# Attention loop: the order of ScalarE's exponentials and copies, and of VectorE's subtraction for XTl

## The edit

In ScalarE's step the exponentials of tile n - 1 now stand ahead of the copy XTh of tile n + 1 and the normalised rows XA of tile n + 2. In VectorE's step the rest XTl is no longer made for tile n + 1 at the end of step n but for tile n in step n, behind the sums of tile n - 2. XTl of tile 0 is made ahead of the steps, as before.

```diff
@@ ScalarE
                 if live(n - 2):
                     weights(n - 2)
+                if live(n - 1):
+                    exps(n - 1)
                 if live(n + 1):
                     turned(n + 1)
                 if live(n + 2):
                     normed(n + 2)
-                if live(n - 1):
-                    exps(n - 1)
@@ VectorE
             def step(n):
                 if live(n - 2):
                     sums(n - 2)
+                if live(n) and later(n, 1):
+                    turned_rest(n)
                 if live(n - 4):
                     moments_of_x2(n - 4)
...
                 if live(n - 3):
                     x2(n - 3)
-                if live(n + 1):
-                    turned_rest(n + 1)
                 if isinstance(n, int) and n == 0:
                     dve.wait_ge(stat1_ready, NT)
                     norms(EPS_A, second, norm_a)
```

## The computation

```python
xn = x * rsqrt(mean(x * x) + EPS) * norm_w            # x: layer-normed rows
q, k, v = heads(xn @ Wq.T + bq), heads(xn @ Wk.T + bk), heads(xn @ Wv.T + bv)
scores = where(causal, -inf, einsum('bhqd,bhkd->bhqk', q, k) * hd ** -0.5)
out = einsum('bhqk,bhkd->bhqd', softmax(scores), v)
return xn + merged(out) @ Wo.T + bo
```

## The kernel as it stood

| | |
|---|---|
| median of 3 runs | 372.57 us (372.11 to 374.15) |
| the profiled execution's own time | 373.67 us |
| its span | 371.8 us |
| busy: PE, PEld | 271.3 us (73%), 227.7 us (61%) |
| busy: DVE, ACT, POOL | 256.9 us (69%), 192.5 us (52%), 259.1 us (70%) |
| chain that ended last, by engine | PE 38%, DVE 26%, ACT 12%, issue 11%, POOL 6%, DMA 3% |
| mean granted TensorE clock | 0.88 |

### Its profile

One profiled execution on the slowest core, in us unless ns is written; L12 is line 12 of the kernel. 1 busy time (PEld: TensorE's weight loads), 2 busy tenths in 40 slices (PEclk: granted clock), 3 DMA queues, 4 the chain that ended last, 5 costly groups with the idle time before them and its releaser, 6 DMA issues.

```text
span 371.8 us, 8020 instructions
## 1 busy us (share of the span) xinstructions
PE 271.3 (73%) x2529; PEld 227.7 (61%) x2529; DVE 256.9 (69%) x688; ACT 192.5 (52%) x395; POOL 259.1 (70%) x215
## 2 busy tenths in 40 slices
PE   0457697767899899898640011599999999999991
PEld 0334466646677677677420000489999898999991
DVE  3997556996888888889748777664757747474530
ACT  0566435235776776777634000256847557475650
POOL 6996359697888888885305960333989898988753
PEclk9988699996999999999975555569999989899998
DMA  8990000530010010010108130103272746825222
GB/s 246 373 381 15 1 1 2 209 132 0 30 56 28 28 56 28 28 56 30 59 29 254 56 113 0 31 28 143 25 259 30 255 104 196 251 45 197 30 28 28
DMA packets 24917, 35.91 MB, mean 97 GB/s; under 512 B 2112, under 2 KB 19520, under 8 KB 24768
## 3 DMA queue, kind: packets, MB, share of 16 engines
q1 hardware_dynamic: 21824, 31.45, 24.5%
q0 software_dynamic: 3072, 4.20, 6.6%
HBM read 29.35 MB, written 6.29 MB: 96 GB/s over the span
## 4 chain that ended last, share of the span: by engine, by line
PE 38%; DVE 26%; ACT 12%; issue 11%; POOL 6%; DMA 3%; DVEq 1%; ACTq 1%; SPq 0%; POOLq 0%
PE bank L1556 12%; PE bank L1548 9%; ACT Ebd L735 7%; PE bank L1503 4%; PE bank L1322 4%; DVE CTX L1144 3%; DVE X L1048 2%; DVE X L1052 2%; POOL X L552 2%; DMA X<-in_x 2%; ACT XA L701 2%; ACT X L726 2%; PE bank L1330 1%; DVE RES L925 1%; PE bank L1313 1%
## 5 line engine op out<-in xcount | busy, mean ns | idle before, releaser
L735 ACT ACTIVATE Ebd<-X 32x512 f32<-32x512 f32 x64 | 40.2, 628 | 9.4 <-DVE X L1052 8.8
L597 POOL TENSOR_TENSOR W2l<-V,W2h 128x1024 fp32r<-128x1024 f32 x16 | 42.1, 2632 | 1.0 <-ACT W2h L790 1.0
L627 POOL DMA_INDIRECT out<-CTX,IDX x16 | 32.9, 2053 | 13.3 <-DVE CTX L1270 11.2
L1548 PE MATMUL bank<-XETf,CTX 128*128 128x256 f32 x128 | 39.2, 389 | 0.0
L1556 PE MATMUL bank<-W2h,rounded 128*128 128x256 f32 x128 | 38.4, 300 | 0.4 <-POOL W2l L597 0.3
L1548 PE MATMUL bank<-rounded,W1h 128*128 128x256 f32 x128 | 38.3, 381 | 0.0
L552 POOL TENSOR_TENSOR X<-X,cf 128x1024 f32<-128x1024 f32 x16 | 38.1, 2383 | 0.0
L1556 PE MATMUL bank<-W2l,rounded 128*128 128x256 f32 x128 | 37.4, 292 | 0.0
L1556 PE MATMUL bank<-W2h,HMl 128*128 128x256 f32 x128 | 37.3, 292 | 0.0
L1256 DVE TENSOR_TENSOR HMl<-bank,rounded 128x512 fp32r<-128x512 f32 x32 | 21.9, 690 | 16.1 <-ACT rounded L801 15.6
L1396 PE MATMUL bank<-rounded,XTh 128*128 128x512 f32 (+1 forms) x128 | 31.1, 367 | 1.6 <-DVE X L1023 1.6
(11 more groups left out here) (211 smaller groups left out, 810.3 us busy)
## 6 DMA issues: line engine op xcount, KB each, us to landing
CTX<-in_w SPq DMA_DIRECT2D x16, 512.0 KB, 6.5
V<-in_w SPq DMA_DIRECT2D x8, 1024.0 KB, 5.4
CTX<-in_ctx SPq DMA_DIRECT2D x4, 1024.0 KB, 11.7
X<-in_x SPq DMA_DIRECT2D x4, 512.0 KB, 7.3
out<-RES SPq DMA_DIRECT2D x16, 128.0 KB, 1.7
x<-RES SPq DMA_DIRECT2D x16, 128.0 KB, 1.8
CTX<-in_b SPq DMA_DIRECT2D x1, 1024.0 KB, 8.9
V<-in_w_qkv SPq DMA_DIRECT2D x1, 768.0 KB, 13.1
```

The costliest lines, as they stand in the source:

```text
L597: nc.gpsimd.tensor_tensor(W2l[:, f, :], W2[:, j, f, :], W2h[:, f, :].bitcast(F32), ALU.subtract).then_inc(w2l_ready, 1)
L627: nc.gpsimd.indirect_dma_start(out[:, :], bass.IndirectOffsetOnAxis(ap=IDX[:, e, h:h + 1], axis=0), Y[:, j, h, :], None, compute_op=ALU.ad ...
L735: last = nc.scalar.activation(Ebd[own, :, b, :], ST[own, :, :], ACT.Copy)
L1548: last = nc.tensor.matmul(bank[f // 2][:, (f % 2) * CAP:(f % 2 + 1) * CAP], w[:, f * P:(f + 1) * P], x, start=k == 0, stop=k == len(passes ...
```

## On the chip

The kernel now needs 0.99% more time.

The change made the kernel slower: median 376.44 us (374.39 to 378.94, 4 runs) against 372.34 us (370.98 to 374.15, 4 runs), a ratio of 1.0099, 95% interval 1.0059 to 1.0138. The profiled execution took 376.56 us, with a span of 374.7 us.

A forecast was written before the change was run, and what follows sets the result against it. The prediction took the attention step to be bound by rings through ScalarE and VectorE, and through TensorE's projections. It summed 372.6 - 3.6 (steps) + 2.6 (start) = 371.6 us, range 368.7 to 374.0.

The forecast's parts named there:

- the start: Before the loop: XTl of tile 1 made behind the norms delays the first scores and shares; late start stays, 2 to 3 us.
- The step: Middle of the attention: 6.93 us falls to 6.6 us, 0.33 less, in some 11 steps, about 3.6 us saved.
- the ring over ScalarE: Attention step: weights, XTh, XA, exponentials, then Vector's sums, shares, transpose, weights; 6.93 us, to become 6.43 us by the change.
- the ring over the exponentials: Changed attention step: sums, XTl, Vector's subtraction of the maxima, exponentials, sums; put at 6.55 us.
- The other ring: Attention step: weights, exponentials, XTh, projections, copy of V, weights; claimed to be about as long, without a sum.
- The delay of the first scores: Start: projections of tile 1 can't finish before 77.5, so first scores and shares come some 2 us later.
- the low clock: Start: TensorE waits longer, so its granted clock probably falls to 0.50 (1.2 GHz) again, keeping the late start of 2 to 3 us.
- The end: Last steps of the attention: they have no XTh and gain nothing.
- The other side: Start: longer wait brings a longer spell at 1.2 GHz, costs 5 us, outweighs the loop, 374.0 us; chance of slower 0.14.

## Afterwards

### Why the prediction was wrong

The main cause of the 4 us (372.34 to 376.44 us, ratio 1.0099, interval 1.0059 to 1.0138) is the start: the change makes XTl of tile 1 (the rest that VectorE subtracts for the projections) behind the norms of the second half, and TensorE waits 3.4 us for it. This alone, put into the kernel before, gave a ratio of 1.0060 (1.0038 to 1.0082); with XTl of tiles 1 and 2 back in their old places the changed kernel stood at 1.0007 (0.9970 to 1.0045). What part XTl of tile 2 has in the difference stays open. What was to pay for the start, a shorter step, did not come: 1.0 us less was forecast and 4.1 more came, and 3.6 of these 5.1 us are the gain that the prediction counted for the steps.

- **The step (failed: "So I expect 6.6 us, 0.33 less, in some 11 steps: about 3.6 us saved").** The prediction took the step from two rings, closed chains of work that come back to their start one step later: one over ScalarE's exponentials and VectorE, one over TensorE's projections and ScalarE's copy of V. It missed a third. GpSimd's spread (it lays queries and keys out for the scores) follows Vector's transpose of queries and keys, GpSimd's residual (three instructions that add the normalised rows and the bias into RES) follows the spread, and while its first instruction ran, Vector's multiplication of the shares made hardly any headway: of the 0.69 us that it takes undisturbed, some 0.55 lay behind that instruction's end. It ended 0.54 to 0.56 us behind it in all eleven steps from tile 2 to tile 12 of both kernels, having taken 0.76 us before and 1.19 after. This ring was 6.94 us long in both. In the kernel before it nearly coincided with the ring over ScalarE: with the multiplication freed of GpSimd, by its factor (the reciprocals of the sums) put into PSUM, that kernel's step is 6.88 us. So shortening the ring over ScalarE alone could bring nothing, and what it freed came back as a longer multiplication. The eleven steps from tile 1 to tile 12 took 76.35 us before and 76.35 after.
- **The size of the ring over the exponentials (right).** The prediction had 6.55 us for the ring sums, subtraction of the maxima, exponentials, sums (its terms add up to 6.54). With the factor in PSUM the changed kernel's step was 6.48 us, eleven steps took 71.25 us, and the chain that ended last ran round this ring; the 0.07 us less match those by which the multiplication had been held. The other ring, over the projections, was put at about the same without a sum; it is not on that chain, and its length stays unmeasured.
- **The multiplication's price (the blind spot).** The prediction counted Vector's multiplication of the shares at what it took in the trace, and did not ask why. The 0.07 us by which it stood above the 0.69 us of an undisturbed one (as at 173.48 in the kernel before) were a sign of the third ring.
- **The start (direction right, mis-sized).** The late XTl of tile 1 was taken as 2 to 3 us, 2.6 in the sum. From the norms' end to the weights of tile 1 the profiled executions show 16.08 and 19.08 us, 3.0 more; by the ratios 1.0099 and 1.0007, the old places of XTl of tiles 1 and 2 are worth some 3.4 us. The medians are 4.1 us apart and the two profiled spans 2.9; where the rest lies no trace shows, and executions of the changed kernel alone go from 374.39 to 378.94 us. The delay of the first scores was put at some 2 us; their maxima came at 81.89 instead of 77.83, 4 us later. TensorE's granted clock went to 0.50 (1.2 GHz) while it waited for XTl of tile 1, and the matmuls behind the wait took 1.22 us, where matmuls of the same form took 0.73 at full clock in the kernel before. XTl of tile 2 came at 84.60 and not at 82.5. That the low clock would come again was right; it came earlier, and twice, from 76 and from 85 us.
- **The end (right).** The prediction gave the last steps no gain, as they have no XTh: weights of tile 12 to tile 15 took 18.77 us before and 18.80 after.
- **The other side.** The strongest way to a slower kernel was to be a longer spell at 1.2 GHz, with 374.0 us; slower had a chance of 0.14. The time went further, because that sum too held the gain of 3.6 us, which was never there.

With XTl of tile 1 ahead of the norms again and the factor in PSUM, the new order took 368.10 us, against 370.90 us for the old order with the factor in PSUM.

The Trainium skill, page "SBUF — State Buffer", section "SBUF: two separate sides", says that VectorE and GpSimd share a pair of ports as an exclusive lock: of a Vector operation with two SBUF inputs and a GpSimd operation that reads SBUF, whichever starts first has the pair for its whole instruction, and the other is blocked. The traces agree: with two SBUF operands the multiplication, which began 0.11 us into GpSimd's instruction, ended 0.56 us behind the end of that instruction, and with one operand in PSUM it took 0.69 us beside the same instruction.

### What to carry to other kernels

When two engines can hold each other up without a semaphore, an instruction's duration is part wait: compare the same instruction across the kernel, and look for one whose end keeps a fixed distance to another engine's. Before a chain is shortened, go round every closed ring of the loop, those through engines that the chain of waits does not show too; where two are equally long, shortening one brings nothing. And when work is moved by one step, write out the first steps: what stands between its old and its new place there may be a stage that the loop itself does not have.

### What the runs showed of the hardware

VectorE and GpSimd held each other up, and the hold went both ways: Vector's multiplication of the shares took 1.19 us instead of 0.69 beside GpSimd's first residual instruction, and GpSimd's second residual instruction took 1.06 us behind the held multiplication and 0.74 us when that read its factor from PSUM. No view shows it as a wait; it is inside the two durations. Moving one operand of 128 x 16 values to PSUM took 0.74% from the time of the kernel before (ratio 0.9926, interval 0.9895 to 0.9957).
